# Joining two partial sums by accumulating DMAs, with weights on another queue and one router chain sooner

**Profiler page.** How to read it: one execution, slowest core, us unless ns; L and a number is a source line. 1 busy time by engine, 2 the same in 40 slices (tenths; PEclk the granted TensorE clock), 3 DMA queues, 4 the chain that set the end, 5 groups by cost and what they waited for, 6 DMA issues and landing times.

```text
span 2032.4 us, 34998 instructions
## 1 busy us (share of the span) xinstructions
PE 1890.7 (93%) x9240; PEld 974.7 (48%) x9241; DVE 1032.0 (51%) x1996; ACT 981.7 (48%) x1915; POOL 981.2 (48%) x1192
## 2 busy tenths in 40 slices
PE   5499999999999999999999879999999999999993
PEld 4344444445444544445333445555555555555541
DVE  2277778787888778787887124212122221212212
ACT  2147666776677666776777422322323332332310
POOL 3444446665666576664644452333333333333356
PEclk9689999999999999999999989999999999999997
DMA  5313234433533354433543597677777777777788
GB/s 181 94 46 74 64 99 125 119 95 127 151 104 101 116 144 117 123 88 115 144 145 125 195 316 270 135 142 142 142 143 140 143 142 144 140 142 144 147 250 307
DMA packets 159527, 288.70 MB, mean 142 GB/s; under 512 B 29040, under 2 KB 61296, under 8 KB 157360
## 3 DMA queue, kind: packets, MB, share of 16 engines
q0 software_dynamic: 46816, 132.00, 28.4%
q1 hardware_dynamic: 109712, 150.02, 25.9%
q10 hardware_dynamic: 2880, 5.24, 0.7%
HBM read 151.41 MB, written 135.22 MB: 141 GB/s over the span
## 4 chain that ended last, share of the span: by engine, by line
PE 73%; DVE 9%; ACT 5%; POOL 4%; DMA 4%; issue 4%; SPq 1%; DVEq 0%; POOLq 0%
PE ps_gu L1669 20%; PE ps_pv L1034 9%; PE ps_exp L1021 8%; PE ps_max L1007 7%; PE ps_y L1688 7%; DVE mx L850 6%; PE ps_misc L929 4%; PE ps_y L1692 4%; PE ps_x L1648 3%; ACT prob L659 2%; DMA wts_sb<-sum_rows 2%; PE ps_misc L917 2%; PE ps_misc L943 2%; PE ps_misc L900 2%; PE ps_misc L978 1%
## 5 line engine op out<-in xcount | busy, mean ns | idle before, releaser
L850 DVE TENSOR_REDUCE mx<-ps_max 128x2 f32<-128x1024 f32 x512 | 617.7, 1220 | 170.3 <-PE ps_max L1007 156.4
L659 ACT ACTIVATE prob<-ps_exp 128x512 f32<-128x512 f32 x1024 | 584.7, 598 | 155.3 <-PE ps_exp L1021 135.5
L1403 POOL DMA_INDIRECT sum_rows<-yt,idx x144 | 224.2, 1557 | 479.8 <-ACT yt L1465 444.4
L1021 PE MATMUL ps_exp<-qs,ks 98*128 98x512 bf16 x1024 | 392.5, 384 | 20.9 <-ACT prob L659 16.8
L1669 PE MATMUL ps_gu<-wts_sb,xT 128*128 x1152 | 402.7, 493 | 0.3
L1007 PE MATMUL ps_max<-ks,qs 96*128 96x512 bf16 x1024 | 310.1, 384 | 6.0 <-DVE mx L850 5.8
L1669 PEld LDWEIGHTS ps_gu<-wts_sb,xT 128*128 128x128 f32 x1152 | 207.3, 190 | 169.7 <-issue 55.3
L1549 DVE COPY hT<-ps_h 128x384 f32<-128x384 f32 x88 | 49.1, 558 | 453.5 <-PE ps_h L1678 453.4
L1455 ACT ACTIVATE gs<-ps_gu 128x192 f32<-128x192 f32 x176 | 58.1, 330 | 398.5 <-PE ps_gu L1669 398.5
L1034 PE MATMUL ps_pv<-prob,vs 128*32 128x512 f32 x2048 | 246.2, 598 | 0.0
L1021 PEld LDWEIGHTS ps_exp<-qs,ks 98*128 98x128 bf16 x1024 | 99.7, 98 | 199.7 <-ACT prob L659 88.4
(11 more groups left out here) (160 smaller groups left out, 2103.3 us busy)
## 6 DMA issues: line engine op xcount, KB each, us to landing
xt<-rows_by_expert SPq DMA_DIRECT2D x144, 264.5 KB, 2.7
dnr_sb<-in_dnr SPq DMA_DIRECT2D x144, 128.0 KB, 2.6
wts_sb<-in_wts POOLq DMA_DIRECT2D x16, 1024.0 KB, 8.2
wts_sb<-sum_rows POOLq DMA_DIRECT2D x32, 512.0 KB, 6.8
qk_parts<-parts POOLq DMA_DIRECT2D x128, 120.0 KB, 3.5
qs<-qk_parts SPq DMA_DIRECT2D x64, 192.0 KB, 3.0
x_sb<-in_x SPq DMA_DIRECT2D x16, 512.0 KB, 4.5
qs<-qk_parts SPq DMA_DIRECT2D x64, 128.0 KB, 2.9
```

What stands on the lines that cost most here:

```text
L659: act.activation(prob[:, s, q], ps_exp[:, q % 2], ACT.Exp, scale=SCALE).then_inc(s_exp, 1)
L850: dve.tensor_reduce(mx[:, k % 2, 4 * s + 2 * p:4 * s + 2 * p + 2], ps_max[:, p], AX_X, ALU.max).then_inc(s_maxd, 1)
L1021: pe.matmul(ps_exp[:, q % 2], ks[0:ROWS + MROWS, kk, s * P:(s + 1) * P], qs[0:ROWS + MROWS, kk, q], start=True, stop=True).then_inc(s_sc, 1)
L1403: pool.indirect_dma_start(SUM[i], bass.IndirectOffsetOnAxis(ap=at, axis=0), yt[:, pair.slot(i)], None, compute_op=ALU.add).then_inc(s_add[ ...
```

**Starting point.**

| what | value |
|---|---|
| time, median of 3 runs | 2035.38 us (2035.28 to 2036.91) |
| profiled execution: its time, its span | 2034.38 us, 2032.4 us |
| TensorE busy | 1890.7 us, 93% of the span |
| VectorE, ScalarE, GpSimd busy | 51%, 48%, 48% |
| moved by DMA | 288.70 MB, mean 142 GB/s |
| HBM read, written | 151.41 MB, 135.22 MB |
| chain of waits, by engine | PE 73%, DVE 9%, ACT 5%, POOL 4%, DMA 4%, issue 4% |

**Reference program.**

```python
def layer(x):                                   # 8 x 512 tokens, D = 512
    x = x + attention(layernorm(x))
    h = layernorm(x)
    scores = sigmoid(h @ router_w.T)
    _, top = top_k(scores + e_bias, 4)
    w = normalised(scores at top)               # zero for the 12 other experts
    routed = 0
    for e in range(16):
        g, u = split(h @ gate_up[e].T)          # 192 wide each
        routed += w[:, e] * (silu(g) * u @ down[e].T)
    shared = silu(h @ sg.T) * (h @ su.T) @ sd.T
    return x + routed + shared
```

**Modification.**

- The router chain of the third last unit (`NU - 3`) runs eight places sooner, all of it inside attention; its slots and scatter stand at places 19 and 20 of the chain instead of 23 and 24.
- The weights of experts 4 to 15 are loaded on ScalarE's queue, two experts behind each of the pairs 0, 1, 2, 3, 5 and 8. GpSimd keeps the loads of experts 0 to 3, and signals all weights as ready after the padding.
- `SUM[0]` is the output tensor itself. After the scatter-adds GpSimd's queue adds `SUM[1]` to it with accumulating DMAs from DRAM to DRAM, two tiles (0.5 MB) each: two late pairs of tiles first, then the ten early ones.
- The outputs of the late pairs are stored with an accumulating DMA on GpSimd's queue (five of the six pairs). Late pairs 0 and 1 are copied by ScalarE. For pairs 2 to 5 VectorE adds the part of `SUM[1]`, loaded on ScalarE's queue. For the last pair both sums are loaded and joined before its matmuls end, and its two tiles are stored plainly by SyncE and ScalarE.

```diff
-        tables = [(of_c(c), by) for c, by in ((b - 3, 0), (b - 2, PLACES)) if c >= 0]
+        tables = [(of_c(c), by - (8 if c == NU - 3 else 0)) for c, by in ((b - 3, 0), (b - 2, PLACES)) if c >= 0]
...
-        tables = [(part(of_c(NU - 3), 24, PLACES), 11), (of_c(NU - 2), PLACES), (of_c(NU - 1), PLACES + APART_C)]
+        tables = [(of_c(NU - 2), PLACES), (of_c(NU - 1), PLACES + APART_C)]
...
+            if c == NU - 3:
+
+                of[19], of[20] = of.pop(23), of.pop(24)
...
+    WEIGHTS_AT = {0: 2, 1: 3, 2: 4, 3: 5, 5: 6, 8: 7}
...
-        def load_sums(n):
-            t = ORDER[n]
-            for o in range(2):
-                src = SUM[o][t * P:(t + 2) * P].rearrange("(t p) d -> p t d", p=P)
-                pool.dma_start(sums[:, o, t:t + 2], src).then_inc(s_sl[n], 16)
-
-        def join(n):
-            t = ORDER[n]
-            if t >= EARLY:
-                return
-            rows = slice(t, t + 2)
-            pool.tensor_tensor(sums[:, 0, rows], sums[:, 0, rows], sums[:, 1, rows], ALU.add).then_inc(s_sum, 1)
-
-            wait(s_sum, t // 2 + 1)
-            pool.dma_start(out[rows].rearrange("t p d -> p t d"), sums[:, 0, rows]).then_inc(s_out, 16)
...
+        def join(t, n):
+
+            rows = slice(t * P, (t + 2) * P)
+            pool.dma_start(SUM[0][rows], SUM[1][rows], accum_op=ALU.add,
+                           max_dma_last_dim=8192).then_inc(s_join[n], 16)
+
+        def add_late(pair):
+            if not pair.summed:
+
+                wait(s_join[pair.h - H1], 16)
+            for i in range(2):
+                wait(s_y, 2 * pair.h + i + 1)
+                pool.dma_start(rows_of(SUM[0], pair.t[i]), yt[:, pair.slot(i)], accum_op=ALU.add).then_inc(s_lst[pair.slot(i)], 16)
+
+        for n in range(2):
+            join(EARLY + 2 * n, n)
+        for m in range(LATE // 2 - 1):
+            for t in (4 * m, 4 * m + 2):
+                join(t, 2)
+            add_late(Pair(H1 + m, (H1 + m) // 2, (H1 + m) % 2))
...
+        def load_sum(o, n, to, s):
+            t = EARLY + 2 * n
+            act.dma_start(sums[:, to], SUM[o][t * P:(t + 2) * P].rearrange("(t p) d -> p t d", p=P)).then_inc(s, 16)
...
+            for e in (2 * n, 2 * n + 1):
+                act.dma_start(wts_sb[:, bass.ds(e, 1)], wts_w[:, bass.ds(e, 1)]).then_inc(s_wr[e // 2], 16)
...
+            if isinstance(pair.h, int) and pair.h in WEIGHTS_AT:
+                two_more(WEIGHTS_AT[pair.h])
+            if is_at(pair, H1 + 1):
+
+                act.wait_ge(s_yp, H1)
+                act.sem_inc(s_acg, 1)
+                for i in range(2):
+                    act.wait_ge(s_add[i], 16 * (NR // 2))
+                    act.sem_inc(s_acg, 1)
+            for n in range(2, LATE // 2):
+                if is_at(pair, H1 + n // 2):
+                    load_sum(1, n, n, s_sl[n])
+            if is_at(pair, H1 + 3):
+                load_sum(0, LATE // 2 - 1, 0, s_sl0)
...
+        def sums_of_last():
+            n = LATE // 2 - 1
+            dve.wait_ge(s_sl0, 16)
+            dve.wait_ge(s_sl[n], 16)
+            dve.tensor_tensor(sums[:, n], sums[:, n], sums[:, 0], ALU.add).then_inc(s_both, 1)
+
+        def y_sum(pair):
+            n = pair.h - H1
             dve.wait_ge(s_yp, pair.h + 1)
-            dve.wait_ge(s_sl[n], 32)
+            if pair.h == H2 - 1:
+                dve.wait_ge(s_both, 1)
+            else:
+                dve.wait_ge(s_sl[n], 16)
             for i in range(2):
 
-                dve.wait_ge(s_add[i], 16 * (NR // 2))
-                after(dve.wait_ge, s_lst[pair.slot(i)], 16 * (pair.q - H1 // 2))
-                dve.tensor_tensor(yt[:, pair.slot(i)], ps_y[:, i], sums[:, 0, pair.t[i]], ALU.add).then_inc(s_half, 1)
-            for i in range(2):
-                dve.wait_ge(s_half, 2 * late + i + 1)
-                dve.tensor_tensor(yt[:, pair.slot(i)], yt[:, pair.slot(i)], sums[:, 1, pair.t[i]], ALU.add).then_inc(s_y, 1)
+                dve.wait_ge(s_lst[pair.slot(i)], 16 * (n // 2))
+                dve.tensor_tensor(yt[:, pair.slot(i)], ps_y[:, i], sums[:, n, i], ALU.add).then_inc(s_y, 1)
...
-        "SUM": [dram(f"sum{i}_rows", [T + P, D]) for i in range(2)],
+        "SUM": [out, dram("second_sum_rows", [T + P, D])],
```

More of the change, by code:

```diff
@@ L832, in of_c @@
             return {-4: [lambda: c_stats(0)], 0: [lambda: c_stats(1)], 12: [router], 13: [best], 14: [chosen],
-                    17: [ranks_of], 19: [weights]}
+                    17: [ranks_of], 18 if c == NU - 3 else 19: [weights]}
         def body(b):
@@ L1087, in attention, with feed_forward @@
     return {"sync": sync, "gpsimd": gpsimd, "scalar": scalar, "vector": vector, "tensor": tensor, "done": done}
-def feed_forward(nc, ctx, T, io, keep, scratch, out, heads):
+def feed_forward(nc, ctx, T, io, keep, scratch, heads):
     wts_w, dnr_w = io
@@ L1106, in feed_forward @@
     PIECES = [[(0, slice(0, I))], [(2 * P, slice(0, P)), (I, slice(P, I))]]
[L1107 to L1110, removed]
     ZERO_ROW = sizes(T)[1]
@@ L1144, in feed_forward @@
     wts_flat = wts_sb[:, :, :].rearrange("p e n -> p (e n)")
-    sums = wts_flat.rearrange("p (o t d) -> p o t d", o=2, d=D)
+    sums = wts_flat.rearrange("p (n t d) -> p n t d", t=2, d=D)
     room = wts_flat[:, (E - 2) * W:(E - 2) * W + NR * (E + 9)]
@@ L1155, in feed_forward @@
     ps_h = own.enter_context(nc.psum_tensor("ps_h", [P, DC, P], F32))
-    s_wr = [sem(f"f_expert_weights{i}") for i in range(2)]
+    s_wr = [sem(f"f_expert_weights{n}") for n in range(E // 2)]
     s_exp = sem("f_experts_ready")
@@ L1179, in feed_forward @@
     s_add = [sem(f"f_y_added{i}") for i in range(2)]
[L1180 to L1184, removed]
+    s_join = [sem(f"f_second_sum_added{n}") for n in ("_late0", "_late1", "_early")]
+    s_sl = [sem(f"f_second_sum_loaded{n}") for n in range(LATE // 2)]
+    s_sl0 = sem("f_first_sum_of_last_pair_loaded")
+    s_both = sem("f_sums_of_last_pair")
+    s_lst = [sem(f"f_late_y_added{r}") for r in range(4)]
+    s_last = sem("f_last_y_stored")
     s_spg = sem("f_sp_gate")
@@ L1201, in __init__ @@
             self.late = known and h >= H1
+            self.summed = known and h >= H1 + 2
             self.j = [(h - H0) * 2 + i for i in range(2)] if self.kind == ROUTED else None
@@ L1268, in load_rest @@
                     s_dn[pair.par], 16)
-        def store_out(pair):
-            for i in range(2):
-                wait(s_y, 2 * pair.h + i + 1)
-                sp.dma_start(out[pair.t[i]], yt[:, pair.slot(i)]).then_inc(s_lst[pair.slot(i)], 16)
         def pad(e):
@@ L1313, in body @@
                 load_rest(following)
-            if before.exists and before.late:
-                store_out(before)
         first = [Pair(h, 0, h) for h in range(2)]
@@ L1322, in sync @@
         pairs(sp, body)
[L1323 to L1326, removed]
+        end = Pair(H2 - 1, (H2 - 1) // 2, (H2 - 1) % 2)
+        wait(s_y, 2 * end.h + 1)
+        sp.dma_start(rows_of(SUM[0], end.t[0]), yt[:, end.slot(0)]).then_inc(s_last, 16)
+        sp.wait_ge(s_last, 32)
     def gpsimd(pool):
@@ L1331, in wait, with load_weights, weights_ready @@
             pool.sem_inc(s_plg, 1)
[L1333 to L1340, removed]
+        def load_weights(e):
+            pool.dma_start(wts_sb[:, bass.ds(e, 1)], wts_w[:, bass.ds(e, 1)]).then_inc(s_wr[e // 2], 16)
+        def weights_ready(n):
+            wait(s_wr[n], 32)
+            for e in range(2):
+                pool.sem_inc(s_exp, 1)
         def all_of(*names):
@@ L1345, in all_of @@
                     wait(s, n)
[L1347 to L1352, removed]
         def between(b):
@@ L1357, in between @@
                 all_of("projected")
[L1358 to L1363, removed]
+            if b in (T // UT - 2, T // UT - 1):
+                for e in range(2):
+                    load_weights(2 * (b - T // UT + 2) + e)
         def pads():
@@ L1373, in gpsimd @@
         chain = heads["gpsimd"](pool, between)
[L1374 to L1384, removed]
+        chain(24, 72)
         pads()
[L1386 to L1389, removed]
+        for n in range(E // 2):
+            weights_ready(n)
         all_of("x2_stored", "cleared")
@@ L1414, in gpsimd @@
             wait(s_add[i], 16 * (NR // 2))
-        def load_sums(n):
-            t = ORDER[n]
-            for o in range(2):
-                src = SUM[o][t * P:(t + 2) * P].rearrange("(t p) d -> p t d", p=P)
-                pool.dma_start(sums[:, o, t:t + 2], src).then_inc(s_sl[n], 16)
-        def join(n):
-            t = ORDER[n]
-            if t >= EARLY:
-                return
-            rows = slice(t, t + 2)
-            pool.tensor_tensor(sums[:, 0, rows], sums[:, 0, rows], sums[:, 1, rows], ALU.add).then_inc(s_sum, 1)
-            wait(s_sum, t // 2 + 1)
-            pool.dma_start(out[rows].rearrange("t p d -> p t d"), sums[:, 0, rows]).then_inc(s_out, 16)
[L1432 to L1440, removed]
+        def join(t, n):
```

(58 more changed lines are left out.)

**Outcome.** New time over old: 0.9953, so close to no change.

| what | before | after |
|---|---|---|
| time, median | 2035.38 us (2035.12 to 2038.12, 5 runs) | 2027.25 us (2024.56 to 2028.55, 5 runs) |
| ratio to before, 95% interval | | 0.9953 (0.9939 to 0.9968) |
| profiled execution: span | 2032.4 us | 2022.3 us |
| moved by DMA | 288.70 MB | 275.58 MB |

The kernel became 8.1 us faster, not 24.7 us. The time lies in the upper end of the forecast range (1995 to 2029), but the gain is a third of the one forecast. The profiled execution is the quickest of the five; it gains 10.1 us of span.

A forecast was written before the change was run, and what follows sets the result against it. The prediction took TensorE's normalisation waits and a DMA-bound ending as the stretches that matter: -8.3 - 16.4 = -24.7 us, from 2035.4 to 2010.7 us, range 1995 to 2029; faster 0.88, same 0.04, slower 0.08.

The forecast's parts named there:

- The first term: Between attention and experts: TensorE's two waits for GpSimd's normalisation shrink by 3.7 + 4.6 = 8.3 us.
- the second: After the last scatter-add: the ending takes about 67 us instead of 83.4, 16.4 us less.
- the 3.72 us wait goes: TensorE's wait before 1152.31 goes, as the third last unit's chain and the weight issues leave the place ahead of the normalisation.
- the 10.18 us wait loses 4.6 us: TensorE's wait before 1180.09: the normalisation's 4.61 us idle for its unit's scatter goes; its own statistics remain.
- the ending takes 67 us instead of 83.4: After the last scatter-add: 33 us joins, 20 adding stores, 11.5 plain transfers and 2.5 last landing, about 67 us.
- 190 GB/s for the joins: In the ending: 6.29 MB of DRAM-to-DRAM joins, rate taken between 134 and 363 GB/s for their longer packets, 33 us.
- 134 GB/s for the adding stores: In the ending: ten adding stores, 2.62 MB, at the scatter-adds' rate, 20 us.
- DMA sets the end: In the ending: accumulating transfers, not matmuls, set the end; TensorE alone would take about 48 us, 35 us less.

**Why the gain was a third of the one forecast.**

The change made the kernel 8.1 us faster (2035.38 to 2027.25 us). The forecast was 24.7 us: 8.3 us from the stretch between attention and experts, 16.4 us from the ending. The direction was right. The first term had the wrong sign, and the second was too small.

**The main cause: the router chain, moved sooner, put a normalisation behind a scatter on GpSimd.** Each router chain is spread over places, and each engine works its own list in order. Of the unit before, the slots and scatter stand at places 23 and 24. Eight places sooner, the normalisation of the third last unit falls on place 24 as well, behind that scatter. GpSimd's timeline after the change:

```profile
1095.76 1.13 POOL L546 DMA_INDIRECT rows_by_expert<-xn,slot_now  x1 [1.26 <-issue]
...
1104.80 0.96 POOL L546 DMA_INDIRECT rows_by_expert<-xn,slot_now  x1 [0.30 <-issue]
1105.83 0.19 POOL L428 TENSOR_SCALAR rs<-mv 128x2 f32<-128x2 f32 x1
...
1108.70 4.15 POOL L455 TENSOR_SCALAR xn<-x,mv,rs 128x512 f32<-128x512 f32 x2 [0.26 <-POOL rs L438]
```

The eight scatter issues hold GpSimd from 1095.76 to 1105.76. The statistics that the normalisation needs were ready at 1098.64, long before that end, as VectorE's timeline shows:

```profile
1097.63 0.68 DVE L728 BATCH_NORM_STATS2 stats<-x 128x6 f32<-128x512 f32 x1
1098.46 0.18 DVE L730 BATCH_NORM_AGGREGATE mv<-stats 128x2 f32<-128x6 f32 x1
```

TensorE, in order too, came to the transposes of this normalisation at 1104.3 and stood for 6.61 us, with all the heads of attention behind them. Then it ran slowly. Busy time by stretch, PE, PEld, DVE, ACT, POOL, granted clock, DMA share and GB/s:

```profile
1090.00:1100.00 10.00, 8.82 (x49) 2.33 (x41) 9.21 (x15) 6.61 (x12) 5.80 (x14) 1.00 0.14 55
1104.00:1111.00 7.00, 0.39 (x5) 0.10 (x2) 0.09 (x1) 0.00 (x0) 5.44 (x10) 0.78 0.41 154
1111.00:1115.00 4.00, 4.00 (x12) 1.79 (x13) 1.22 (x1) 2.17 (x4) 3.20 (x4) 0.52 0.19 37
```

The granted clock was 1.00 (2.4 GHz) before the wait and 0.52, close to 1.2 GHz, in the 4 us behind it; the four transposes there took 1.08 us, where with no wait ahead they took 0.66 us. The page "TensorE: Matmul & The Clock Gate" of the Trainium skill, section "What's actually happening", gives these two levels and says that an idle array falls to the lower one; by that rule, the trace agrees. From the last transposes that both have near 1011 to its end, attention took 134.3 us instead of 125.3, 9.0 us more with the same matmuls. TensorE was idle 17.4 us of it instead of 10.3: these 7.1 us are the wait and what the heads lost around it. It was busy 116.9 us instead of 115.1, at a clock of 0.96 instead of 0.99. That second part is not shown to come from the wait: with only the ending changed TensorE was busy 116.6 us, and with the normalisation ahead of the scatter 118.0 us.

Three runs show this as the cause. With the sooner chain as the only change the kernel took 2043.44 us, 8.3 us more than its reference. With the chain put back and the rest of the change kept it took 2017.81 us, 9.4 us less than the change. And with the chain kept sooner but the normalisation listed ahead of the scatter, one line, it took 2016.37 us, 10.9 us less. The last two set medians of this series against the 2027.25 us of the first; the traces say the same, as TensorE's idle time in attention is 17.8 us with the sooner chain alone, 9.8 us with the chain put back and 11.0 us with the normalisation ahead of the scatter. The forecast had looked only at where the chain leaves, the stretch behind attention; attention, where the chain arrives, had no term in the sum.

**The step that the 3.72 us wait goes, because the chain and the weight issues leave the place ahead of the normalisation, was wrong.** It stayed: 3.73 us with everything changed, 3.73 us with the chain put back, 3.74 us with the normalisation ahead of the scatter, 3.72 us with only the ending changed, 3.84 us with the chain alone. The weight issues did stand there, but the normalisation was not waiting for them. It needs VectorE's statistics, which in the kernel before stood behind the first pair's product. VectorE's timeline of before:

```profile
1144.69 0.42 DVE L1573 TENSOR_TENSOR hid<-ps_gu,gs 128x128 f32<-128x128 f32 x2 [2.22 <-ACT gs L1455]
...
1146.84 0.18 DVE L727 BATCH_NORM_AGGREGATE mv<-stats 128x2 f32<-128x6 f32 x1
```

The last of them ended at 1147.02, the weight issues on GpSimd at 1147.12, and GpSimd's first step behind both began at 1147.22. With nothing else in the way GpSimd, after the change, stands idle for 1.50 us and is released by that same instruction. Two things ended at nearly the same time, and only the one on the engine looked at was seen. This also takes away 3.7 of the 8.3 us.

**The step that the 10.18 us wait loses 4.6 us was right.** It became 5.51 us, 4.67 us less, and the normalisation no longer stands for its unit's scatter. What remains is GpSimd's own work from VectorE's statistics, ready at 1179.14, to the first normalised tile at 1184.27. It took the moved weights too: with the sooner chain alone GpSimd stood for loads of weights there, and the wait was 7.96 us.

**A wait left out: inputs that came late.** TensorE waited 5.53 us at 1255.03 for a load of normalised inputs; before, that wait was 0.6 us. It was 5.4 us in both other runs that load weights on ScalarE's queue, 2.5 us in two pieces in the run that changed only the ending, and absent in the run that changed only the router chain; both of these keep the loads on GpSimd's queue. Tied to the pairs, the last ten of the weight loads go out 16 to 26 us later, with the work around them 8 to 13 us later: the DMA share between 1150 and 1200 us fell from 0.87 to 0.69, and between 1200 and 1250 us it is near full in both, 1.01 and 0.97. The page "Trainium Kernel Development and Optimization" of the Trainium skill, section "Key Constraints", says that the queues of SyncE, ScalarE and GpSimd share the same 16 DMA engines; the trace agrees in that the share stops near 1 with the loads on either queue. That the later weight loads delay the inputs fits this but was not tested by itself. In the measured time this part is small: with the chain put back, weights on ScalarE's queue gave 2017.81 us and weights on GpSimd's 2015.67 us, a difference inside the intervals.

**The step that the ending takes 67 us instead of 83.4 was right in kind and 6.6 us too long.** It took 60.4 us. The transfers were priced at 190 GB/s for the joins and 134 GB/s for the adding stores, 53 us together; all 8.91 MB went at 197 GB/s, in 45.3 us. In the trace the packets of the joins are those of 8 KB and the packets of the adding stores those of 2 KB. The joins took 30.8 us (204 GB/s) where 33 had been priced, the adding stores 14.2 us (185 GB/s) where 20 had been: the larger part of the error was the price of the stores, taken from scatter-adds between matmuls. DMA sets the end, as forecast: its share is 0.95, and TensorE is busy 42.3 of the 60 us. It reaches TensorE through the buffers of the late outputs, for which VectorE waited 16.5 us in six pieces. The chain of waits after the change has these pieces:

```profile
1962.50 7.51 DMA out<-second_sum_rows
...
1971.24 12.75 DMA out<-yt
...
1985.29 15.90 DMA out<-yt
```

The two adding stores of 256 KB in this chain land after 12.75 and 15.90 us, and VectorE may not overwrite a buffer sooner. They stand behind joins on the same queue: the first store was issued by 1971.24, and the first 2 KB packet of that queue starts at 1977.9. With the ending as the only change the kernel took 2015.67 us, 19.5 us less than its reference.

Together: ending -19.5 us, sooner chain +8.3 us, both from runs with that part alone; their sum is -11.2 us, and the measured -8.1 us leaves 3.1 us. That is within the intervals of the parts (by its interval the chain alone costs between 4.3 and 13.4 us), so what it consists of stays open. Against the forecast, the chain stands at +8.3 us where -8.3 us had been put, 16.6 us, which is the whole shortfall; the ending gave 3.1 us more than its 16.4 us, and the last 3.1 us took that back.

TensorE's busy time over the whole profiled execution is 1890.8 us after and 1890.7 us before. Between 1011 us and the routed pairs it was busy 6.7 us more, at a lower clock, but 1.8 us less ahead of that and 5.1 us less in the ending. So the 10.1 us of span are idle time, and the clock explains none of the result as a whole.

**What to carry to other kernels.**

Before a chain of work is moved sooner, look at what each engine has in its list at the new place, not only at what leaves the old one: a short step that TensorE needs, put behind 10 us of scatter issues, made TensorE wait 6.6 us, more than the 4.7 us that the move took off a later wait. When two conditions end within 0.2 us of each other, taking one away gains nothing; look at the engine that produces the operands before a wait is counted as gone. A sum of two buffers in DRAM need not pass through SBUF: with joins and late stores as accumulating DMAs the ending moved 12.8 MB instead of 26.2 MB and fell from 83 to 60 us, with the DMA engines still full.

**What the runs showed of the hardware.**

In the ending after the change, accumulating DMAs moved 197 GB/s, counted over the time that their packets took on the 16 DMA engines: joins from DRAM to DRAM in 8 KB packets 204 GB/s, stores from SBUF in 2 KB packets 185 GB/s. Plain 2 KB packets in the same 60 us took 95 ns each, those of the adding stores 177 ns, 1.9 times as long. The indirect scatter-adds of the kernel before, 2 KB packets too, took 242 ns each between 1300 and 1900 us, 134 GB/s; they ran beside other transfers, and how much of their price is the scattering was not isolated. In the ending of before, where all transfers are plain, 363 GB/s were reached.
